# Silu of the gates by tanh, one tile at a time, in a state-space block with a quantized FFN on eight cores

## The diff under test

- Silu of a gate z is written as (z/2)(1 + tanh(z/2)). The 0.5 is put into `xt_own`, the gates' moving operand. ScalarE makes the tanh (`early_tanh`, `gate_tanh`), VectorE one `scalar_tensor_tensor` (`early_silu`, `gate_silu`), for tiles 0 and 1 together and then for each tile by itself, from PSUM. One table set of ScalarE holds both Exp and Tanh and is loaded once ahead of the loop; the copies `gate_raw` of tiles 2 to 7 are gone.
- In each slot ScalarE makes the decays of the next group ahead of the exponentials of a history unit, and VectorE runs `read_group` ahead of `weighted`. GpSimd weights 12 units in place of 10.
- The low half of the split `W_x` (`wx_lo`) and `wx_last` are made by GpSimd instead of VectorE, in fewer and wider instructions; four of the eight `diagonal_a` of GpSimd go behind its first `history_gain`s.
- Gates 2 to 7 are computed in other slots and banks (`gate_p`: all six in bank 7); dt products, the first `arguments` and the first exponentials have other banks and another order. On the DMA queue the write of B and C no longer stands behind the wait for the other scratch writes.

```diff
-    CATCH_UP, BLANK_SLOT, PAD_SLOT = NG4 + 1, 18, GROUPS - 6
+    CATCH_UP, BLANK_SLOT, PAD_SLOT = NG4, 22, GROUPS - 6
     UNITS_AT = {s: (s + 5,) for s in range(CATCH_UP)} | {CATCH_UP: (CATCH_UP + 5, CATCH_UP + 6)} | {
         s: (s + 6,) for s in range(CATCH_UP + 1, UNITS_H - 6)}
-    EARLY_EXP = CATCH_UP + 5
-    POOLED_AT = {s: s + 6 for s in range(NG4 + 3, UNITS_H - 6, 2)}
+    POOLED_AT = {CATCH_UP: CATCH_UP + 5} | {s: s + 6 for s in range(CATCH_UP + 1, UNITS_H - 6, 2)}
     POOLED = tuple(POOLED_AT.values())
-    LEAD_TURN, LEAD_TAIL, LEAD_GAIN, LEAD_OWN = 7, 9, 8, 6
+    LEAD_TURN, LEAD_TAIL, LEAD_GAIN, LEAD_OWN, LEAD_GATE = 7, 9, 8, 6, 8
...
-                    elif m == 2:
-                        pe.wait_ge(soft_done, 6 + WHOLE)
-                    elif m == 3:
-                        pe.wait_ge(g_raw, 3)
                     else:
-                        pe.wait_ge(tdtu_done, m - 1)
-                        pe.wait_ge(carry_done, m - 2)
+                        pe.wait_ge(tdtu_done, m)
+                        pe.wait_ge(carry_done, m - 1)
...
                 arguments(0)
+                for d in range(5, DT):
+                    dt_product(d)
                 turn_gain(0)
-                arguments(1)
-                arguments(2)
+                for h in range(1, 4):
+                    arguments(h)
                 turn_gain(1)
+                arguments(4)
+                for tb in range(HB):
+                    contract(0, tb)
+                turn_carry(0)
+                arguments(5)
                 gate(2)
-                arguments(3)
-                arguments(4)
-                contract(0, 0)
-                contract(0, 1)
-                turn_carry(0)
-                gate(3)
-                arguments(5)
                 for s in range(1, GROUPS + 1):
-                    if s == CATCH_UP:
-                        arguments(EARLY_EXP)
-                        gate(LATE_GATES)
-                    for h in UNITS_AT.get(s, ()):
-                        if h != EARLY_EXP:
-                            arguments(h)
+                    mine = UNITS_AT.get(s, ())
+                    for h in mine[:1]:
+                        arguments(h)
+                    if s == NG4 - 1:
+                        turn_carry(1)
                     for d in at_slot(s, 2):
                         if d > 1:
                             contract(d, 0)
                     for d in at_slot(s, 2):
                         if d > 1:
                             turn_carry(d)
-                    if s == NG4 - 1:
-                        turn_carry(1)
-                    if s == 2:
-                        turn_gain(2)
+                    for h in mine[1:]:
+                        arguments(h)
                     for d in at_slot(s, LEAD_TURN):
-                        if d >= 3:
+                        if d >= 2:
                             turn_gain(d)
-                    for d in at_slot(s, LEAD_GAIN):
-                        if d in GATE_TILES[1:]:
-                            gate(d + 1)
+                    for m in at_slot(s, LEAD_GATE):
+                        if m > 2:
+                            gate(m)
...
-                for i in range(2):
-                    copied = act.activation(wx_hi[:, :, SF + R * i:SF + R * (i + 1)], wxraw[:, :, 0:R], ACT.Copy)
-                copied.then_inc(wx_split, 1)
+                act.activation(wx_hi[:, :, SF:].rearrange("p d (i r) -> p d i r", r=R),
+                               wxraw[:, :, 0:R].unsqueeze(2).broadcast_to([P, DT, 2, R]), ACT.Copy).then_inc(wx_split, 1)
...
-                def silu_gates(first, last):
-                    act.preload_act_table_set(SILU_SET)
-                    act.wait_ge(g_raw, last)
-                    act.activation(g[:, first:last, :], g[:, first:last, :], ACT.Silu).then_inc(g_done, 1)
-                    act.preload_act_table_set(LN_EXP_SET)
+                def gate_tanh(m):
+                    act.wait_ge(gate_done, m + 1)
+                    if m > EARLY_GATES:
+                        act.wait_ge(g_done, m)
+                    act.activation(th[:, :], gate_p[m][:, 0:OWN], ACT.Tanh).then_inc(th_done, 1)
+                def early_tanh():
+                    act.wait_ge(g_raw, EARLY_GATES)
+                    act.activation(early_th, g[:, 0:EARLY_GATES, :], ACT.Tanh).then_inc(th_done, EARLY_GATES)
...
+                act.preload_act_table_set(EXP_TANH_SET)
+                exponentials(0)
                 copy_turned(0)
-                act.preload_act_table_set(LN_EXP_SET)
-                exponentials(0)
                 exponentials(1)
                 exponentials(2)
+                exponentials(3)
                 copy_turned(1)
-                gate_raw(2)
-                exponentials(3)
                 exponentials(4)
                 decays(0)
                 copy_carry_t(0)
                 copy_carry(0)
-                gate_raw(3)
+                early_tanh()
                 skip_diagonal(0)
                 for s in range(GROUPS):
-                    decays_first = s in POOLED_AT
                     for d in at_slot(s, 1):
                         if 1 < d < DT - 1:
                             copy_carry(d)
-                    if decays_first:
+                    if s < GROUPS - 1:
                         decays(s + 1)
-                    for h in UNITS_AT.get(s, ()):
-                        if h != EARLY_EXP:
-                            exponentials(h)
                     if s == NG4 - 1:
                         copy_carry_t(1)
+                    for h in UNITS_AT.get(s, ()):
+                        exponentials(h)
+                    if s == NG4 - 1:
                         copy_carry(1)
                     if s == GROUPS - 6:
                         copy_carry_t(DT - 1)
-                    if s < GROUPS - 1 and not decays_first:
-                        decays(s + 1)
-                    if s == GROUPS - 6:
                         copy_carry(DT - 1)
                     for d in at_slot(s, 2):
                         if 1 < d < DT - 1:
                             copy_carry_t(d)
-                    if s == CATCH_UP - 1:
-                        exponentials(EARLY_EXP)
-                    if s == 2:
-                        copy_turned(2)
-                    for d in at_slot(s, LEAD_GAIN):
-                        if d in GATE_TILES[1:]:
-                            gate_raw(d + 1)
-                    if s == CATCH_UP:
-                        gate_raw(LATE_GATES)
+                    for m in at_slot(s, LEAD_GATE):
+                        gate_tanh(m)
                     for d in at_slot(s, LEAD_TURN):
-                        if d >= 3:
+                        if d >= 2:
                             copy_turned(d)
-                    if s in SILU_SLOTS:
-                        first = LATE_GATES * SILU_SLOTS.index(s)
-                        silu_gates(first, first + LATE_GATES)
...
-                    dve.tensor_copy(xt_own[:, k, :], tp[k][:, HIST:]).then_inc(own_done, 1)
-                dve.wait_ge(wx_split, 1)
-                dve.tensor_copy(wx_last[:, 0:SF], wxraw[:, DT - 1, :])
-                dve.tensor_copy(wx_last[:, SF:].rearrange("p (i r) -> p i r", r=R),
-                                wxraw[:, DT - 1, 0:R].unsqueeze(1).broadcast_to([P, 2, R]))
-                dve.tensor_tensor(wx_lo[:, :, 0:SF], wxraw[:, :, :], wx_hi[:, :, 0:SF].bitcast(F32), ALU.subtract)
-                for i in range(2):
-                    left = dve.tensor_tensor(wx_lo[:, :, SF + R * i:SF + R * (i + 1)], wxraw[:, :, 0:R],
-                                             wx_hi[:, :, SF + R * i:SF + R * (i + 1)].bitcast(F32), ALU.subtract)
-                left.then_inc(wx_rest, 1)
+                    dve.tensor_scalar(xt_own[:, k, :], tp[k][:, HIST:], 0.5, None, ALU.mult).then_inc(own_done, 1)
...
+                def early_silu():
+                    dve.wait_ge(th_done, EARLY_GATES)
+                    dve.scalar_tensor_tensor(out=g[:, 0:EARLY_GATES, :], in0=early_th, scalar=1.0,
+                                             in1=g[:, 0:EARLY_GATES, :], op0=ALU.add,
+                                             op1=ALU.mult).then_inc(g_done, EARLY_GATES)
+                def gate_silu(m):
+                    dve.wait_ge(th_done, m + 1)
+                    dve.scalar_tensor_tensor(out=g[:, m, :], in0=th[:, :], scalar=1.0,
+                                             in1=gate_p[m][:, 0:OWN], op0=ALU.add, op1=ALU.mult).then_inc(g_done, 1)
...
-                    catching_up = s == CATCH_UP
                     if s % NG4 == 1 and s >= NG4:
                         gate_y(s // NG4 - 1)
                     scan_group(s)
-                    mine = UNITS_AT.get(s, ())
-                    if catching_up:
-                        weighted(EARLY_EXP)
+                    read_group(s)
+                    if s == 0:
+                        early_silu()
```

(82 more changed lines are left out.)

## The program it belongs to

```python
proj = hidden_states @ W_in.T                  # hidden_states: layernorm of (4, 512, 512)
x, gate = proj[..., :D_IN], proj[..., D_IN:]   # D_IN = 1024
xc = conv_b + sum(conv_w[:, j] * xpad[:, j:j + L, :] for j in range(4))
x = silu(xc)
ssm = x @ W_x.T                                # 32 step features, 16 for B, 16 for C
ts, Bm, Cm = rms(ssm[..., :32]), rms(ssm[..., 32:48]), rms(ssm[..., 48:])
dt = softplus(ts @ W_dt.T + b_dt)
# per token t: state = state * exp(dt_t * A) + (dt_t * x_t) * B_t;  y_t = sum over 16 states of state * C_t
y = (ys + x * D) * silu(gate)
x1 = input + y @ W_out.T
out = x1 + ffn(layernorm(x1))                  # weights of 4 bits, 1376 inner columns
```

## Where the time went without the edit

| | before |
|---|---|
| times of 3 runs | 296.83, 305.1 and 308.23 us (median 305.1) |
| the profiled execution | 297.16 us, span of its slowest core 295.0 us |
| spans of all cores | 292.7 to 295.0 us |
| mean granted TensorE clock of the cores | 0.956 to 0.981 of full speed |
| busy: TensorE / VectorE | 264.6 us (90%) / 245.9 us (83%) |
| busy: ScalarE / GpSimd | 180.2 us (61%) / 206.0 us (70%) |
| the chain that ended last, by engine | TensorE 62%, VectorE 15%, ScalarE 12%, issue 6%, DMA 2% |

### Its profile

The page is one execution under the profiler, slowest core; times in us unless marked ns, Lnnn a source line. Parts: engine busy times, 40 slices in busy tenths (PEclk is TensorE's granted clock), DMA queues, the critical chain, the costliest instruction groups (busy, mean ns, idle before and its releaser), DMA issues.

```text
span 295.0 us, 4761 instructions; the slowest of 8 cores (292.7 to 295.0 us)
## 1 busy us (share of the span) xinstructions
PE 264.6 (90%) x1630; PEld 185.4 (63%) x1630; DVE 245.9 (83%) x288; ACT 180.2 (61%) x374; POOL 206.0 (70%) x184
## 2 busy tenths in 40 slices
PE   6778998998687889999999699879999889999994
PEld 2366785445454466666766367556555679999992
DVE  3599878347897879999999999989988899998822
ACT  4484857976788277667868668749515344544421
POOL 2394956424955635999999898995615499999740
PEclk9999999869799799999999779999999999999998
DMA  6974321299900000000000000021126427434001
GB/s 88 295 188 126 87 86 42 61 197 291 365 7 0 0 2 0 3 0 1 2 0 2 0 1 3 2 80 63 32 55 174 137 79 215 126 103 120 30 0 71
DMA packets 12579, 23.12 MB, mean 78 GB/s; under 512 B 2666, under 2 KB 4122, under 8 KB 12428
## 3 DMA queue, kind: packets, MB, share of 16 engines
q1 hardware_dynamic: 12556, 22.83, 27.6%
HBM read 21.86 MB, written 0.96 MB: 77 GB/s over the span
## 4 chain that ended last, share of the span: by engine, by line
PE 62%; DVE 15%; ACT 12%; issue 6%; DMA 2%; POOL 1%; SPq 1%; DVEq 0%; ACTq 0%
PE bank L749 15%; PE bank L712 10%; PE bank L51 7%; PE bank L52 6%; PE bank L53 6%; PE bank L759 4%; PE bank L631 4%; ACT bank L1032 3%; DVE bank L1279 3%; PE bank L726 3%; DMA x_raw<-x 2%; PE bank L781 2%; PE bank L746 2%; DVE e_hist L1267 1%; DVE wx_lo L1197 1%
## 5 line engine op out<-in xcount | busy, mean ns | idle before, releaser
L1471 POOL TENSOR_TENSOR gain<-dtu_o,bb 128x1024 f32<-128x1024 f32 x32 | 75.5, 2359 | 15.7 <-DVE bank L1279 8.8
L1279 DVE TENSOR_TENSOR_SCAN bank<-bank,gain 128x1024 f32<-128x1024 f32 x32 | 73.2, 2288 | 2.7 <-ACT bank L1032 1.6
L749 PE MATMUL bank<-prod,ident 128*128 128x256 f32 x244 | 63.4, 404 | 0.0
L749 PEld LDWEIGHTS bank<-prod,ident 128*128 128x128 f32 x244 | 46.8, 198 | 20.4 <-issue 9.7
L712 PE MATMUL bank<-a_diag,tail_dt 32*128 32x512 f32 x128 | 38.3, 706 | 8.5 <-DVE e_hist L1267 5.9
L1289 DVE TENSOR_TENSOR prod<-bank,cc 128x1024 f32<-128x1024 f32 x32 | 38.9, 1214 | 1.2
L1032 ACT ACTIVATE bank<-late_dt,a_neg 128x255 f32<-128x255 f32 x96 | 39.7, 462 | 0.0
L1267 DVE TENSOR_TENSOR e_hist<-bank,dtu_t 128x1024 f32<-128x1024 f32 x22 | 26.5, 1214 | 13.4 <-ACT bank L1019 13.4
L1019 ACT ACTIVATE bank<-bank 128x1024 f32<-128x1024 f32 x22 | 22.0, 1008 | 21.6 <-PE bank L712 21.4
L1479 POOL TENSOR_TENSOR e_hist<-e_hist,dtu_t 128x1024 f32<-128x1024 f32 x10 | 23.5, 2354 | 5.9 <-ACT e_hist L1019 5.6
L1526 POOL TENSOR_TENSOR wg_lo<-q,wg_hi 128x512 fp32r<-128x512 f32 (+1 forms) x14 | 17.3, 1250 | 10.9 <-ACT wg_hi L1125 10.7
(11 more groups left out here) (188 smaller groups left out, 571.2 us busy)
## 6 DMA issues: line engine op xcount, KB each, us to landing
wraw<-w_in SPq DMA_DIRECT2D x16, 256.0 KB, 3.8
q<-qw_gu SPq DMA_DIRECT2D x12, 256.0 KB, 4.1
bb<-bc_scratch SPq DMA_DIRECT2D x4, 512.0 KB, 9.1
cc<-bc_scratch SPq DMA_DIRECT2D x4, 512.0 KB, 13.5
wo<-w_out SPq DMA_DIRECT2D x1, 2048.0 KB, 19.5
q_late<-qw_gu SPq DMA_DIRECT2D x8, 256.0 KB, 3.2
q_late<-qw_d SPq DMA_DIRECT2D x6, 256.0 KB, 3.6
x_raw<-x SPq DMA_DIRECT2D x4, 256.0 KB, 6.8
```

Source lines behind the costliest of these rows:

```text
L749: last = pe.matmul(yp, ident[:, :], prod[:, s % RP, n, :], start=False, stop=(g4 == NG4 - 1 and n == count - 1))
L1279: dve.tensor_tensor_scan(state[s % 2], state[s % 2], gain[:, s % RG].rearrange("p n t -> p (n t)"), 0.0, ALU.mult, ALU.add).then_inc(h_don ...
L1471: pool.tensor_tensor(gain[:, s % RG], dtu_o[:, d % 2:d % 2 + 1, :].broadcast_to([P, 4, OWN]), bb[:, 4 * g4:4 * g4 + 4, :], ALU.mult).then_ ...
```

## Forecast, written ahead of the run

Different engines bind: TensorE from 24 to 46 us, engines waiting in turn from 57 to 71, mainly TensorE and VectorE in the loop. 1.2 + 2.3 + 5 - 1.5 = 7.0 us off 297.2 gives 290.2 us, range 284.5 to 299.0.

## Timing with the edit

Run time went up by 1.9%.

The changed kernel took 303.88, 301.54, 303.74 and 303.12 us, median 303.4 us, against 296.83 and 297.85 us of the kernel before; the ratio of the means is 1.019 with a 95% interval of 1.011 to 1.027. It is slower by about 5.7 us; whether by more than 2% stays open.

A forecast was written before the change was run, and what follows sets the result against it.

The forecast's parts named there:

- 1.2 us of the start: 24 to 46 us: W_x's low half off VectorE starts the convolution some 4 us earlier, bringing about 1.2 us of TensorE's idle time.
- 2.3 us more up to the first scan: 57 to 71 us: table load and gates move out of the first scan's way; it comes 2.3 us earlier beyond the first gain.
- 5 us for the Silu blocks and the handover between groups: Loop, 76:98 and 158:190: two Silu blocks with their table loads fall away; 5 us taken back, handover between groups included.
- 1.5 us for new work: Loop: charge of 1.5 us for VectorE's new products, less weighting given to GpSimd, and two gates moved onto TensorE.
- The stated way to a slower time: Loop: GpSimd sets the pace, VectorE's 3 us come on top, start's gain lost: 303 us; slower by over 2%: 0.08.

## Looking back

### Why the prediction missed

The prediction was 290.2 us, with a range of 284.5 to 299.0; the changed kernel took 303.4 us. The main cause first. The change puts `read_group` ahead of weighting on VectorE and decays ahead of exponentials on ScalarE, and these two orders together cost about 11.4 us: the changed kernel took 303.4 us, with both orders put back 292.0, and the kernel before (297.8 beside it) with the new orders alone 306.2. The rest of the change is a gain of about 6 us, which they swallow.

- **The sum had no term for the two orders.** The prediction added 1.2 us of the start, 2.3 us more up to the first scan and 5 us for the Silu blocks and the handover between groups, took off 1.5 us for new work, and came to 290.2 us. This is the step that failed: the reordering was given no cost, and the one term near it, the handover between groups, was counted as a gain. Yet the slot was full: before, VectorE was busy 50.91 and TensorE 51.75 of the 52 us from 106 to 158. A history unit is a loop over one pair of PSUM banks: arguments on TensorE, exponential on ScalarE, weighting on VectorE, bank free, next arguments. Each of the two orders puts a step of that loop behind work that is not urgent or not yet possible.
- **Decays first** costs 7.3 us when the weighting stands ahead of the read: 299.3 against 292.0 us. ScalarE stood 27.5 us in all waiting for VectorE to release the state buffer, and the exponentials behind the decays in its queue waited along; with exponentials first it was 8.2 us. From one group's scan to the next this is 0.7 us in each of ten of the 32 slots of the loop.
- **The read first** costs as much by itself as both orders do: with the exponentials put back ahead of the decays and the read left first, the kernel took 303.8 us. In the changed kernel TensorE stood 18.2 us waiting for VectorE to free the bank; with both orders put back 8.2 us. Decays first adds nothing on top, presumably because VectorE has its read of 1.23 us to do while the exponential is late: slots 6 and 8 (slot 6 is the time from the scan of group 6 to that of group 7) are 0.2 us longer in the changed kernel than with both orders put back, and 0.7 us longer with the decays alone first. So putting back VectorE's order gave 4.1 us, ScalarE's alone nothing, both 11.4 us.
- **Where the read-first order loses the time** can be read from the traces, though no run takes it apart. From scan 0 to scan 31 the changed kernel is 10.5 us longer than with both orders put back. Slots 7 and 15 hold 1.7 and 1.4 us of it: VectorE's sum over the history now runs behind the read, under a weighting on GpSimd, and takes 2.16 and 1.86 us instead of 0.67 on every core. (In the kernel before with the new orders alone it was slot 11: 2.65 us instead of 1.04, and the slot 1.8 us longer.) Slots 10 and 18 hold 1.1 and 1.3 us: ahead of them TensorE stood idle for 2.50 and 2.21 us (core 0) and its clock fell. Between scans 8 and 24 it ran at 1.2 GHz for 7.3 us in the changed kernel, as a mean of the cores, and not at all in the two runs with VectorE's order put back. A read starts 2.39 us after its scan's start where a weighting starts after 2.20, which is the 0.2 us of several other slots. How the remaining 4 us or so come about, half of them in slots 0 and 2, stays open.
- **1.2 us at the projection: too small.** The first gate product starts 2.55 us earlier (44.73 to 42.18 us, means of the cores). TensorE's idle time from its first projection product to there fell from 2.3 to 0.6 us, some of it ahead of 24 us, where the prediction's window of 24 to 46 us did not reach. The first projection product itself started 0.55 us earlier, but that is hardly the change: with the new orders alone the kernel before started it 0.35 us earlier too.
- **2.3 us more up to the first scan, 3.5 us in all: not there.** The softplus and the first weighting do come 2.3 and 2.5 us earlier, but scan 0 only 0.5 us. With the gates gone from that place TensorE stood idle for 2.81 us (core 0) before the fourth set of arguments, and the clock was granted at 0.52 (1.2 GHz) from 58 to 68 us. Arguments took 2.08 us instead of 1.13 and the contraction 3.64 instead of 2.00. With six useless matmuls in the gap the clock stayed at 1.00 and scan 0 came 2.7 us earlier, so 3.2 us ahead of the kernel before. The Trainium skill, "TensorE: Matmul & The Clock Gate", section "HAM oscillation — how this bites in real kernels", describes matmul work that starts cold again after every wait. The trace agrees with its 2.08 us instead of 1.13 behind the idle stretch: work taken off an engine ahead of a wait can lose most of its gain to the clock.
- **5 us for the Silu blocks, less 1.5 us of new work: the net 3.5 us is 4.8, from other places.** With both orders put back, the way from scan 0 to scan 31 is 135.1 us instead of 140.0. Of this 1.1 us lies in slots 0 to 3, with the first Silu block, 2.4 us in slots 4 to 7, where the catch-up unit was moved, and 1.3 us in slots 16 to 19, with the second Silu block. But in slot 19, which shrank by 1.7 us, VectorE's sum over the history took 2.32 us before and 0.66 us with both orders put back, which accounts for all of it: not the table loads, but a collision with GpSimd (see below). What the first Silu block gave by itself was not taken apart. The charge of 1.5 us cannot be judged by its run: without the six new products the kernel took 303.5 us, as with them, but their six slots became 2.7 us shorter while others grew by as much, two of them through longer history sums.
- **The stated way to a slower time was another one.** It named GpSimd as the pace maker and gave 303 us. That the time came out so is chance: GpSimd was less busy in the loop, not more, 42.93 us of the 50 from 113 to 163 us on core 0, against 48.85 before, and with both orders put back and its new work kept it was busy 47.41 us and the kernel took 292.0 us. It waited like the rest.

### What to carry to other kernels

In a loop where several engines are full, an order is a cost like an instruction: for each engine ask which of the two neighbours can run now and which one somebody else waits for, and put last the one that waits for a buffer of this same slot. Undo orders in pairs before judging one of them, since the gain of one can be hidden by the other. Look also at what runs on GpSimd under a VectorE instruction with two SBUF inputs when its place changes. And where work is moved off TensorE just ahead of a wait, look at the granted clock behind it before counting the gain.

### What the runs showed of the hardware

VectorE and GpSimd shut each other out in some instructions. VectorE's sum over the history (two SBUF inputs, one of them a single column repeated, 128x256) takes 0.67 us alone. The timeline of the kernel after, core 0:

```profile
71.41 2.34 POOL L1458 TENSOR_TENSOR gain<-dtu_o,bb 128x1024 f32<-128x1024 f32 x1
72.52 1.78 DVE L1248 SCALAR_TENSOR_TENSOR g<-prod,g 128x512 f32<-128x512 f32 x1
...
147.86 2.35 POOL L1466 TENSOR_TENSOR e_hist<-e_hist,dtu_t 128x1024 f32<-128x1024 f32 x1 [0.71 <-ACT e_hist L1008]
148.90 1.86 DVE L1227 TENSOR_TENSOR_SCAN tail_dt<-one,late_dt 128x256 f32<-128x256 f32 x1
...
150.18 0.58 POOL L1474 TENSOR_TENSOR gain<-gain,carry 128x4 f32<-128x4 f32 x1
```

The sum started at 148.90 us, under a GpSimd weighting, and ended at 150.76, 0.55 us after that one ended at 150.21; GpSimd's next small instruction, 0.20 us elsewhere, took 0.58 and ended with it. The product L1248, also with two SBUF inputs, took 1.78 us and ended 0.55 us after GpSimd's instruction. With VectorE's order put back, all of these sums in the loop took 0.66 or 0.67 us on all eight cores. The products that read a PSUM bank, 1.21 us, did not stretch under GpSimd's work. The Trainium skill, "SBUF — State Buffer", section "Who interferes with whom", says that a VectorE instruction with two SBUF inputs contends with a GpSimd instruction that reads SBUF, and calls the port pair that they share an exclusive lock. The trace agrees: the sum ended only 0.55 us after GpSimd's instruction had ended. The longest of these sums took 2.65 us, so the place of a 0.67 us instruction was worth up to 2.0 us.

The low clock also came back inside the loop of the changed kernel. On core 0 the stretched sum of slot 7 ended at 112.77 us and the next weighting, behind its read, at 117.42; TensorE had waited 2.50 us for it. The next summing of a group's states (L741) took 3.31 us instead of 1.89 to 1.99:

```profile
117.56 1.13 PE L704 MATMUL bank<-a_diag,tail_dt 32*128 32x512 f32 x4 [2.50 <-DVE e_hist L1237]
...
119.43 3.31 PE L741 MATMUL bank<-prod,ident 128*128 128x256 f32 x8
```
